# Taking one semaphore wait out of GpSimd's queue in a two-layer graph kernel

## The chip, the cores and the metric

The kernel runs on one core of a Trainium2 chip. A time is device time in microseconds (us) of that core. The kernel before was run three times on its own, and one execution was recorded by the hardware profiler.

## The reference

The inputs are x (2048 x 256) and an adjacency matrix adj (2048 x 2048), with small weights. Two layers follow one another, each behind a layer norm:

```python
h = jnp.maximum(_layernorm(x), 0.0)
# layer 0: attention over adj, plus a graph convolution, gated
hW     = h @ W_sa
e      = where(adj != 0, exp(-leaky_relu(s_left[:, None] + s_right[None, :], 0.01)), 0)
x_a    = (e / (sum(e, 1) + 1e-5)) @ hW
x_b    = adj @ (h @ W_gcnb) + b_gcnb
x      = x + sigmoid(gate_a * x_a + gate_b * x_b)
# layer 1: attention inside the windows given by ptr
h      = jnp.maximum(_layernorm(x), 0.0)
scores = (where(mask, q @ k.T * scale, 0) + adj + adj) * where(mask, 1, -1e6)
x      = x + (softmax(scores) * mask) @ v
```

Here s_left and s_right are products of hW with the two halves of a_sa, the gates are sigmoids of products with gate weights, and mask says whether two rows are in the same graph of ptr.

## The kernel before

Each engine has its own instruction stream, written by hand, and the streams are tied together by semaphores alone. Nothing reorders them: an instruction that waits holds everything behind it on its engine. The rows of x are 16 tiles of 128 rows (NT = 16), loaded and normalised in four groups of four (CT = 4).

The kernel has a prelude (0 to about 57 us), a main loop over four column chunks of the adjacency (to about 198 us) in which TensorE works without a break, and a software-pipelined turn per tile for the second layer (to 251 us). The change is in the prelude, which runs like this.

- **Layer norm.** VectorE takes the moments of a group of x tiles (`moments(g)`: bn_stats L1013, bn_aggr L1016, variance plus epsilon L1018). GpSimd raises that to the power -0.5 (`inv_deviation(g)`, L467). VectorE makes the shift (L1023, `shift(g)`), ScalarE makes h (L521), TensorE turns it (L730), and ScalarE and VectorE take turns at keeping hT (L526, L1029).
- **Norms of the weights.** ScalarE sums squares of W_sa, W_gcnb and the gate weights (L547), TensorE sums them over the partitions (L762), VectorE keeps them (L1056), GpSimd takes the power -0.5 (L472), and VectorE scales the three weight tiles in place with it: three tensor_scalar instructions of one line, L1071, on w_b (512 elements a partition), w_b's gate columns (4) and w_sa (512). They add 1 each to `w_scaled`. Ahead of them VectorE multiplies w_sa by a_sa (four instructions of L1062) and makes the shift of group 1 (L1023).
- **First products.** TensorE turns the first four tiles of h, multiplies Wq by Wk (L769), waits for `w_scaled` to be 3 (L772), and then goes through the 16 tiles in pairs: `times_weights` (L744, four 128x262 fp32 products as eight passes a pair), turning the next pair (L730), and `spread_s` (L756). For each tile ScalarE keeps the high half of the product (L532), and VectorE runs `keep_tile`: a copy of four columns (L1036), the low half (L1037), and a diagonal matrix ident * s for `spread_s` (L1043, tensor_scalar, 128 elements). Behind the first two tiles VectorE takes the moments of group 2, and behind tile 5 those of group 3.
- **Comparison with ptr.** GpSimd made a row of indices in the place of s_row (iota, L461) and compares it with ptr (L480, `cmp_ptr`, 33 partitions x 2048, fp32 in, bf16 out, in the place of e_hi). ScalarE waits for `cmp_made` before it overwrites s_row (L540), and TensorE uses cmp_ptr later (L823, L832).

GpSimd's order in the prelude is: constants and iota, power for group 0 (L467), power of the weight norms (L472), power for group 1, comparison L480, power for groups 2 and 3, a memset (L482), and then x_in + 0.5 of the first chunk (L488, 128 x 1024 fp32).

Of the kernel before, what the change touches and what calls it, by code (L numbers as in the profile page):

```python
# [44 lines left out]
def two_graph_layers(nc, x, adj, adj_t, W_sa, a_sa, W_gcnb, b_gcnb, gate_w, gate_b, ptr,  # L45
# [16 lines left out]
    with ExitStack() as ctx:  # L62
# [3 lines left out]
        def sem(name):  # L66
            return ctx.enter_context(nc.semaphore(name))
# [143 lines left out]
        w_scaled = sem("w_scaled")  # L211
# [117 lines left out]
        def apart(eng):  # L329


            eng.sem_inc(passed, 1)
# [118 lines left out]
        @block.gpsimd  # L451
        def _(eng):

            eng.memset(ident[:, :], 0.0).then_inc(consts_made, 1)
            eng.memset(ones[:, :], 1.0).then_inc(consts_made, 1)
            eng.memset(ones_b[:, :], 1.0).then_inc(consts_made, 1)
            eng.memset(half_neg[:, :], -0.5).then_inc(consts_made, 1)
            eng.wait_ge(consts_made, 4)
            eng.affine_select(out=ident[:, :], in_=ident[:, :], compare_op=ALU.not_equal, fill=1.0, base=0,
                              pattern=[[-1, P]], channel_multiplier=1).then_inc(consts_made, 1)  # L460
            eng.iota(iota_n, pattern=[[1, N]], base=0, channel_multiplier=0,  # L461
                     allow_small_or_imprecise_dtypes=True).then_inc(iota_made, 1)


            def inv_deviation(g):
                eng.wait_ge(var_made, g + 1)
                eng.tensor_tensor(rstd[:, CT * g:CT * g + CT], var_e[:, CT * g:CT * g + CT],  # L467
                                  half_neg[:, CT * g:CT * g + CT], ALU.pow).then_inc(rstd_made, 1)

            inv_deviation(0)  # L470
            eng.wait_ge(norm_made, 1)
            eng.tensor_tensor(norm_inv[:, :], norm_sq[:, :], half_neg[:, 0:3], ALU.pow).then_inc(inv_made, 1)  # L472
            for g in range(1, CT):
                inv_deviation(g)
                if g == 1:

                    eng.wait_ge(iota_made, 1)
                    eng.wait_ge(ptr_made, 1)
                    eng.wait_ge(w_scaled, 3)
                    eng.tensor_scalar(cmp_ptr, iota_n, ptr_f[:, :], None, ALU.is_ge).then_inc(cmp_made, 1)  # L480

            eng.memset(hb16[:, :, 0, D + 2], 1.0).then_inc(consts_made, 1)  # L482


            def add_half(k):
                eng.wait_ge(x_read, 16 * (k + 1))
                apart(eng)
                eng.tensor_scalar(x_in[:, :, :], x_in[:, :, :], 0.5, None, ALU.add).then_inc(half_ready, 1)  # L488

            def inv_deviations(k):  # L490
                eng.wait_ge(mvb_ready, CT * (k + 1))
                apart(eng)
                eng.tensor_scalar(veb[:, :], mvb[:, :, 1], LN_EPS, None, ALU.add).then_inc(ve_ready, 1)  # L493
                eng.wait_ge(ve_ready, k + 1)
                eng.tensor_tensor(rs_all[:, bass.ds(CT * k, CT)], veb[:, :], half_neg[:, 0:CT], ALU.pow) \
                   .then_inc(rs_ready, 1)

            with eng.Fori(0, NC) as k:
                add_half(k)
                inv_deviations(k)  # L500
# [958 lines left out]
```

## Time and profile before

| | us |
|---|---|
| median of the runs (3, from 257.07 to 257.37) | 257.07 |
| profiled execution, its own time | 257.07 |
| its span, first to last instruction | 255.3 |
| outside the span | 1.77 |
| TensorE busy with products | 237.5 (93%) |
| VectorE busy | 195.1 (76%) |
| ScalarE busy | 149.1 (58%) |
| GpSimd busy | 31.9 (12%) |

A timeline row gives the start, the duration, the engine (PE is TensorE's products, PEld its weight loads, DVE VectorE, ACT ScalarE, POOL GpSimd), the line, the operation, out<-in, the shape of one and the count, and in brackets the idle time of the engine just before it and what ended that. Rows of one line that follow each other are merged: then the duration is that of all of them. The chain of waits is followed back from the last instruction and told in order of time. The engines' queue order is the program's, so that a row that starts late held all that stand behind it.

### The profile page before, as it was taken

The numbers are of one execution on the slowest core, as the hardware profiler recorded it, in microseconds if no ns is written. First come the engines' busy times: TensorE is split into PE (matmuls) and PEld (weight loads), VectorE is DVE, ScalarE is ACT, GpSimd is POOL, SyncE is SP. The second block draws the span as 40 slices with busy tenths as digits, with TensorE's granted clock in tenths as the row PEclk, the third lists the DMA queues.
The fourth block names the chain that finished last, engine by engine and source line by source line (L and its number), as shares of the span: only waits on it lengthen the run. The fifth ranks groups of instructions, "written<-read, shape, count | busy, mean of one in ns | idle before, by whom it ended". The sixth has DMA issues, their size and how long they took to land.

```text
span 255.3 us, 5927 instructions
## 1 busy us (share of the span) xinstructions
PE 237.5 (93%) x1861; PEld 207.2 (81%) x1861; DVE 195.1 (76%) x521; ACT 149.1 (58%) x316; POOL 31.9 (12%) x29
## 2 busy tenths in 40 slices
PE   0499999999999999999999999999999899999982
PEld 0487898978888888888888888888888789999970
DVE  0868875369999749689789698797793598778883
ACT  2645754358974857704985535896131767777741
POOL 4472600000000000006000051000070010000000
PEclk9999999999999999999999999999999999999997
DMA  6999259700000980023940020000110001111112
GB/s 185 350 352 387 87 190 389 220 27 1 3 0 3 332 328 0 3 70 120 392 160 0 0 82 0 0 0 0 45 37 1 0 1 44 41 41 41 41 62 68
DMA packets 19966, 26.19 MB, mean 103 GB/s; under 512 B 1900, under 2 KB 11628, under 8 KB 19948
## 3 DMA queue, kind: packets, MB, share of 16 engines
q1 hardware_dynamic: 18800, 25.43, 28.5%
q10 hardware_dynamic: 1148, 0.53, 0.9%
q8 instruction: 9, 0.15, 0.2%
q14 instruction: 9, 0.07, 0.1%
HBM read 23.86 MB, written 2.10 MB: 102 GB/s over the span
## 4 chain that ended last, share of the span: by engine, by line
PE 83%; DVE 7%; ACT 3%; DMA 2%; issue 2%; POOL 1%; DVEq 0%; ACTq 0%
PE bank L845 22%; PE bank L862 11%; PE bank L864 11%; PE bank L860 11%; PE bank L787 5%; PE bank L927 4%; PE bank L913 4%; PE bank L744 3%; PE bank L936 2%; PE bank L945 2%; DMA adjt<-in_x 2%; DVE st L1013 2%; PE bank L769 1%; ACT adjt L521 1%; PE bank L730 1%
## 5 line engine op out<-in xcount | busy, mean ns | idle before, releaser
L862 PE MATMUL bank<-hd,e_hi 128*128 128x257 f16 x256 | 70.2, 274 | 0.0
L860 PE MATMUL bank<-hd,e_hi 128*128 128x257 f16 x256 | 69.7, 272 | 0.0
L864 PE MATMUL bank<-hd,e_lo 128*128 128x257 f16 x256 | 69.4, 271 | 0.0
L845 PE MATMUL bank<-hb,adjt 128*128 128x259 f16 (+1 forms) x512 | 59.0, 273 | 0.0
L845 PEld LDWEIGHTS bank<-hb,adjt 128*128 128x128 bf16 x512 | 49.7, 97 | 7.6 <-issue 0.4
L607 ACT ACTIVATE e_hi<-e_mask 128x1024 f16<-128x1024 f32 x32 | 33.8, 1059 | 35.3 <-DVE e_mask L1142 31.1
L1149 DVE SCALAR_TENSOR_TENSOR e_lo<-e_mask,e_hi 128x1024 f16<-128x1024 f32 x32 | 40.5, 1294 | 3.2 <-ACT e_hi L607 2.9
L597 ACT ACTIVATE e_raw<-s_row,nbias 128x512 f32 (+1 forms) x64 | 40.8, 707 | 1.2 <-issue 0.5
L1142 DVE SCALAR_TENSOR_TENSOR e_mask<-e_raw,adjt 128x1024 f32<-128x1024 f32 x32 | 37.9, 1223 | 4.4 <-ACT e_raw L597 3.3
L864 PEld LDWEIGHTS bank<-hd,e_lo 128*128 128x128 f16 x256 | 25.2, 98 | 3.3
L860 PEld LDWEIGHTS bank<-hd,e_hi 128*128 128x128 f16 x256 | 24.5, 96 | 3.9
L862 PEld LDWEIGHTS bank<-hd,e_hi 128*128 128x128 f16 x256 | 24.6, 96 | 3.5
L493 POOL TENSOR_SCALAR veb<-mvb 128x4 f32<-128x4 f32 x4 | 0.9, 225 | 162.4 <-DVE mvb L1217 162.4
L913 PE MATMUL bank<-e_mask,w_qk 128*128 128x128 f32 x128 | 16.9, 275 | 0.0
L927 PE MATMUL bank<-w_v,e_mask 128*128 128x257 f32 x64 | 16.5, 381 | 0.0
L744 PE MATMUL bank<-w_b,x_all 128*128 128x262 f32 x64 | 15.7, 388 | 0.0
L787 PE MATMUL bank<-w_sa,x_all 128*128 128x256 f32 x64 | 15.7, 388 | 0.0
L913 PEld LDWEIGHTS bank<-e_mask,w_qk 128*128 128x128 f32 x128 | 15.6, 192 | 0.0
L1113 DVE SCALAR_TENSOR_TENSOR hd<-bank,dp_s,hd 128x256 f16<-128x256 f32 x16 | 7.5, 482 | 7.7 <-ACT hd L576 7.7
L744 PEld LDWEIGHTS bank<-w_b,x_all 128*128 128x128 f32 x64 | 11.9, 195 | 1.8
L521 ACT ACTIVATE adjt<-adjt,ln_b,rstd 128x256 f32<-128x256 f32 x16 | 8.6, 590 | 6.9 <-DVE ln_b L1023 4.9
L787 PEld LDWEIGHTS bank<-w_sa,x_all 128*128 128x128 f32 x64 | 11.5, 190 | 1.3
(136 smaller groups left out, 339.4 us busy)
## 6 DMA issues: line engine op xcount, KB each, us to landing
adjt<-in_adj_t SPq DMA_DIRECT2D x16, 1024.0 KB, 10.0
adjt<-in_x SPq DMA_DIRECT2D x4, 512.0 KB, 7.5
x_in<-in_x SPq DMA_DIRECT2D x4, 512.0 KB, 3.5
out<-e_mask SPq DMA_DIRECT2D x16, 128.0 KB, 1.7
diag<-in_adj SPq DMA_DIRECT2D x16, 64.0 KB, 4.0
w_sa<-in_L_gnn_W_sa ACTq DMA_DIRECT2D x1, 256.0 KB, 4.8
w_b<-in_L_gnn_W_gcnb SPq DMA_DIRECT2D x1, 256.0 KB, 5.2
e_mask<-in_L_gnn_Wq SPq DMA_DIRECT2D x1, 256.0 KB, 7.6
```

Of the source, the lines that this page charges most:

```text
L597: ins = eng.activation(e_raw[:, q * PW + n * CW:q * PW + (n + 1) * CW], s_row[:, bass.ds(k * CW, CW)], ACT.Exp, scale=SLOPE - 1.0, bias=nb ...
L607: eng.activation(e_hi[:, slot * PW:(slot + 1) * PW], e_mask[:, q * PW:(q + 1) * PW], ACT.Copy, scale=E_SCALE).then_inc(hi_ready, 1)
L744: mm = eng.matmul(bank[2 + t % 4][:, 0:D + 6], hT[:, kk, t * P:(t + 1) * P], w_b[:, kk, :], start=(kk == 0), stop=(kk == KT - 1))
L787: mm = eng.matmul(bank[2 + t % 4][:, 0:D], hT[:, kk, t * P:(t + 1) * P], w_sa[:, kk, :], start=(kk == 0), stop=(kk == KT - 1))
L845: mm = eng.matmul(bank[4 + r][:, 0:cols], adjt_b[:, bass.ds(2 * word + 1, P, 2)], hb16[:, j, part, 0:cols], start=(j == 0 and part == 0), ...
L860: eng.matmul(bank[r][:, 0:D + 1], high, hd16[:, j, 0, 0:D + 1], start=(j == 0), stop=False, skip_group_check=True)
L862: eng.matmul(bank[r][:, 0:D + 1], high, hd16[:, j, 1, 0:D + 1], start=False, stop=False, skip_group_check=True)
L864: mm = eng.matmul(bank[r][:, 0:D + 1], low, hd16[:, j, 0, 0:D + 1], start=False, stop=(j == NT - 1), skip_group_check=True)
L913: mm = eng.matmul(G_T[:, c * P:(c + 1) * P], w_qk[:, kk, c * P:(c + 1) * P], h1T[:, q, kk * P:(kk + 1) * P], start=(kk == 0), stop=(kk == ...
L927: mm = eng.matmul(V[q][:, 0:D + 1], h1T[:, q, kk * P:(kk + 1) * P], w_v[:, kk, :], start=(kk == 0), stop=(kk == KT - 1))
L1142: eng.scalar_tensor_tensor(out=e_mask[:, q * PW:(q + 1) * PW], in0=e_raw[:, q * PW:(q + 1) * PW], scalar=1.0, in1=adjt[:, bass.ds((k % 2) ...
L1149: eng.scalar_tensor_tensor(out=e_lo[:, slot * PW:(slot + 1) * PW], in0=e_mask[:, q * PW:(q + 1) * PW], scalar=E_SCALE, in1=e_hi[:, slot * ...
```

## The change

One of three waits in front of the comparison on GpSimd is taken out. The comparison had waited until the index row was made, until ptr was converted, and until VectorE had scaled all three weight tiles; now it waits for the first two alone. No instruction is added or moved on any engine, and lines behind it have a number lower by one.

```diff
                 if g == 1:
 
                     eng.wait_ge(iota_made, 1)
                     eng.wait_ge(ptr_made, 1)
-                    eng.wait_ge(w_scaled, 3)
                     eng.tensor_scalar(cmp_ptr, iota_n, ptr_f[:, :], None, ALU.is_ge).then_inc(cmp_made, 1)
```

## Rows read from the trace of the kernel before

**Rows 1.** The page: busy time of each engine, and the chain's shares by engine.
```profile
PE 237.5 (93%) x1861; PEld 207.2 (81%) x1861; DVE 195.1 (76%) x521; ACT 149.1 (58%) x316; POOL 31.9 (12%) x29
...
PE 83%; DVE 7%; ACT 3%; DMA 2%; issue 2%; POOL 1%; DVEq 0%; ACTq 0%
```

**Rows 2.** Chain of waits in order of time: start, us, engine, tile, line.
```profile
12.38 3.41 PE bank L769 x8
...
18.28 1.35 DVE hc L1036
...
30.09 0.66 PE bank L730 x4
```

**Rows 3.** Timeline of GpSimd, 0 to 32 us (columns as told above).
```profile
11.41 1.14 POOL L467 TENSOR_TENSOR rstd<-var_e,half_neg 128x4 f32<-128x4 f32 x1 [0.95 <-DVE var_e L1018]
14.07 5.44 POOL L480 TENSOR_SCALAR e_hi<-s_row,ptr_f 33x2048 bf16<-33x2048 f32 x1 [1.51 <-DVE w_sa L1071]
...
28.66 0.27 POOL L482 MEMSET hb<- 128x16 f16 x1
29.07 2.78 POOL L488 TENSOR_SCALAR x_in<-x_in 128x1024 f32<-128x1024 f32 x1
```

**Rows 4.** Timeline of VectorE, 8 to 40 us.
```profile
12.65 0.16 DVE L1023 SCALAR_TENSOR_TENSOR ln_b<-mv,rstd 128x4 f32<-128x4 f32 x1
12.83 0.63 DVE L1071 TENSOR_SCALAR w_b<-w_b,norm_inv 128x512 f32<-128x512 f32 x2
13.37 0.48 DVE L1071 TENSOR_SCALAR w_sa<-w_sa,norm_inv 128x512 f32<-128x512 f32 x1
...
17.47 0.42 DVE L1037 SCALAR_TENSOR_TENSOR hb<-bank,hb 128x258 f16<-128x258 f32 x1
17.80 1.79 DVE L1043 TENSOR_SCALAR e_raw<-ident,hc 128x128 f32<-128x128 f32 x1
...
18.36 1.24 DVE L1037 SCALAR_TENSOR_TENSOR hb<-bank,hb 128x258 f16<-128x258 f32 x1
19.65 0.29 DVE L1043 TENSOR_SCALAR e_raw<-ident,hc 128x128 f32<-128x128 f32 x1
19.86 1.40 DVE L1013 BATCH_NORM_STATS2 st<-adjt 128x6 f32<-128x256 f32 x4
...
30.82 1.11 DVE L1043 TENSOR_SCALAR e_raw<-ident,hc 128x128 f32<-128x128 f32 x1
```

**Rows 5.** Groups by shape, VectorE, 8 to 33 us: count, busy us, mean ns.
```profile
L1071 DVE TENSOR_SCALAR w_b<-w_b,norm_inv 128x512 f32<-128x512 f32 x1 | 0.5, 490 | 0.0
```

**Rows 6.** Timeline of ScalarE, 0 to 60 us: the first use of s_row.
```profile
26.97 0.59 ACT L540 ACTIVATE s_row<-bank 128x512 f32<-128x512 f32 x1
```

**Rows 7.** Timeline, all engines, 116 to 116.9 us.
```profile
116.32 2.79 POOL L488 TENSOR_SCALAR x_in<-x_in 128x1024 f32<-128x1024 f32 x1
116.46 1.99 DVE L1149 SCALAR_TENSOR_TENSOR e_lo<-e_mask,e_hi 128x1024 f16<-128x1024 f32 x1
```

**Rows 8.** Two lines by themselves: duration ns, minimum/median/maximum.
```profile
L1149 DVE SCALAR_TENSOR_TENSOR e_lo<-e_mask,e_hi x32: 1212/1226/1990, 61.8 to 189.1; 128x1024 f16<-128x1024 f32 x32
...
L495 POOL TENSOR_TENSOR rs_all<-veb,half_neg x4: 1037/1744/1753, 114.5 to 209.7; 128x4 f32 x4
```

**Rows 9.** Timeline of TensorE, 0 to 75 us.
```profile
12.17 3.62 PE L769 MATMUL bank<-e_lo,e_mask 128*128 128x256 f32 x8
15.58 2.17 PE L744 MATMUL bank<-w_b,x_all 128*128 128x262 f32 x8
...
40.57 1.99 PE L787 MATMUL bank<-w_sa,x_all 128*128 128x256 f32 x8
```

**Rows 10.** Stretches of 1 us: busy us of five engines, PEclk, DMA share, GB/s.
```profile
249.00:250.00 1.00, 0.37 (x2) 0.00 (x0) 0.66 (x4) 0.68 (x3) 0.00 (x0) 1.00 0.03 8
...
251.00:252.00 1.00, 0.71 (x2) 0.30 (x2) 0.26 (x2) 0.00 (x0) 0.00 (x0) 0.78 0.10 36
252.00:253.00 1.00, 0.00 (x0) 0.00 (x0) 0.23 (x1) 0.00 (x0) 0.00 (x0) 0.50 0.28 96
```

## The prediction, made before the changed kernel was run

> **What bounds the kernel now.** I read the page first: TensorE is busy for 93% of the span and carries 83% of the chain that ended last [rows 1]. From about 30 us on the chain is nearly only TensorE's own work [rows 2], so time that is lost or won before that point goes to the end almost whole. Behind it nothing has room to give: the main loop has no gap on TensorE. So the whole question is the prelude, and there I read GpSimd's timeline, then VectorE's.
>
> The wait that goes is real. GpSimd's power for group 1 ends at 11.41 + 1.14 = 12.55, and the comparison L480 starts at 14.07, with 1.51 us idle put down to L1071 [rows 3]. It then runs 5.44 us, to 19.51.
>
> Who needs its result? The first is ScalarE's L540 at 26.97 [rows 6], 7.5 us after the comparison's end. So an earlier result is worth nothing by itself.
>
> What matters is who is disturbed while it runs. L1043 on VectorE takes 0.29 at 19.65, but the one at 17.80 takes 1.79 and ends at 19.59, 0.08 behind the comparison's end [rows 3, 4]. The same again at 30.82: 1.11 us, to 31.93, 0.08 behind the end of GpSimd's L488 (29.07 + 2.78 = 31.85). L1037, which also ran under the comparison at 17.47, takes an ordinary 0.42. L1043 is a tensor_scalar from SBUF to SBUF. So this form is held until a long GpSimd instruction is over, and one with a PSUM input is not. The chain goes through the first of these stalls (DVE hc L1036, 1.35 us from 18.28, which stood behind L1043) [rows 2].
>
> L1071 is of the very form that is held: tensor_scalar, fp32, SBUF to SBUF, with a scalar per partition. The wait that is taken out is what kept the comparison behind it.
>
> **The change part by part.**
>
> *The comparison starts earlier.* Its other two waits have long been met. Between GpSimd instructions with met waits the gap is 0.14 us (L482 ends at 28.93, L488 starts at 29.07) [rows 3], so it starts at 12.55 + 0.14 = 12.69, and in any case between 12.5 and 12.8, and ends at 12.69 + 5.44 = 18.13. VectorE's first L1071 started at 12.83 because L1023 ended at 12.81 [rows 4]. GpSimd is first by about 0.14 us.
>
> *L1071 is held.* The first ends at 18.13 + 0.08 = 18.21. The other two take from the end of the first (12.83 + 0.49 = 13.32 [rows 5]) to 13.85 [rows 4], 0.53 us. So w_scaled is 3 at 18.74 and no longer at 13.85. Held behind it on VectorE: keep_hT(1) (L1029), w_qk (L1075) and then keep_tile. None of these waits for anything that is late by itself.
>
> *TensorE.* It was busy with L769 until 12.38 + 3.41 = 15.79 [rows 2], which hid the scaling until then; the cover is 15.79 - 13.85 = 1.94 us, and the new delay of 18.74 - 13.85 = 4.89 is larger. The first L744 starts at about 18.84: +3.05 us. ScalarE's hb_high waits for those products, VectorE's keep_tile for both, so all move by the same.
>
> *The old stall goes.* With the comparison over at 18.13, L1043 of the first tile (now at about 20.8) is free. In the trace it held back the second tile: its L1037 starts at 18.36, its L1043 would start 0.33 later (as 17.47 to 17.80) and L1013 0.21 after that (as 19.65 to 19.86), at 18.90. L1013 started at 19.86 [rows 4]. So 0.96 us comes back: -0.96. From L1013 the moments, the power, the shift and ScalarE's h follow in a row, and TensorE waits for them. The second stall (30.82) moves with GpSimd's L488 and was off the chain; it stays as it is.
>
> *TensorE's clock.* The trace shows L769 at 3.62 us for eight passes of 256 columns, and L787 at 1.99 for the same count and shape [rows 9]: at 12 to 16 us TensorE ran at its lower level, 1.2 GHz, and by L744 at 15.58 (2.17 for eight) nearly all at 2.4 GHz. At the end of the kernel the granted clock falls to half in the stretch 251 to 252, behind a stretch in which TensorE had 0.37 us of work in 1 us [rows 10]. After the change a gap of 3.05 us without any product stands directly behind L769, where there was none. So the lower level will most likely hold, or come back, for the first L744. All eight passes of the first pair slower is 3.62 - 1.99 = 1.63; none slower is 0. The second tile's sum, which L1013 stands behind, needs all eight. I take three quarters, +1.2, since the trace's own gap at the end was smaller and had that effect, and some of the eight may fall at the higher level. Later pairs at the lower level have slack against VectorE's chain for the most part; I allow +0.6 more at the far end.
>
> *A rule weighed.* L1149 on VectorE has two SBUF inputs. At 116.46, 0.14 us behind the start of L488 on GpSimd, it took 1.99 us, 0.78 more than a usual one, and was over before L488 was (119.11) [rows 7, 8]. The Trainium skill, in SBUF — State Buffer, Who interferes with whom, says that VectorE and GpSimd share one pair of ports as an exclusive lock, and that an instruction with two SBUF inputs or in a two-port mode fully blocks until the one that issued first is finished. For L1043 the trace agrees (1.79 and 1.11, both to GpSimd's end). For L1149 it does not: by the rule it would have ended behind 119.11. By the rule the sum is as mine; by L1149's figure the hold on L1071 would be short.
>
> *Sum.* +3.05 - 0.96 + 1.2 = +3.3. Against the profiled execution's 257.07 (span 255.3 and 1.77 around it, and the same as the median of the runs) that is 260.4 us.
>
> **The rivals.**
>
> *A: held, but the clock stays high.* The first pair runs at 2.4 GHz. +3.05 - 0.96 = +2.1: 259.2. For it: the gap is a single one, and L769 was dense. Against: the clock was low throughout L769, and the end of the trace shows it falling on less.
>
> *B: VectorE is not held, or gets in first: the other side.* The margin is 0.14 us at 12.8. GpSimd's L495 took 1.74 in three of four cases and 1.04 in the one with VectorE idle enough [rows 8], so GpSimd can be the one that waits. Were L1071 to run at 12.83 as before, or to slip in after a short hold as L1149 did (0.78 us, so w_scaled at 14.6, still under L769's 15.79), TensorE would lose nothing, and the comparison would end somewhere from 18.1 to 19.3, taking 0.2 to 0.96 off the old stall. That gives 256.1 to 256.9. It decides where w_scaled comes before 15.79. Against it: L1043 at 30.82 was held, 1.75 us into L488, right to its end, so a short hold would only bring L1071 to a point where the trace shows it is held anyhow. The skill's same section says that issue order decides who blocks; by that B needs VectorE to be first, which gives B's time.
>
> *C: nothing changes.* The hold exists but is shorter than TensorE's cover of 1.94 us, and the stall at L1043 stays. 257.0. It needs the same as B.
>
> *D: the lower clock lasts several pairs.* Each further pair of eight at the lower level is up to +1.63, part of it under VectorE's chain: 261.2 to 262.5.
>
> **How the numbers follow.** Forecast (held, lower clock for most of the first pair, 259.8 to 261.1): 0.50. A: 0.25. B: 0.10. C: 0.06. D: 0.09. The range takes in the forecast, A with its uncertainty of the start (258.7), and the near end of D (261.5), and leaves out B, C and most of D. About 0.2% (0.5 us) is what a measurement of this kernel can tell from no change. Faster by more than that is most of B, 0.08; within it the rest of B and C, 0.08; slower 0.84.
>
> **What would show it.** GpSimd's comparison at 12.5 to 12.8 with about 5.4 us; the first L1071 at 12.8 with about 5.4 us instead of 0.49, ending 0.1 behind the comparison; the first L744 at 18.6 to 19.0 with about 3 us idle ahead, put down to VectorE; no L1043 over 0.3 before 25 us; L1013 of group 2 at 22 to 23.5 instead of 19.86; first L744 group of eight at 2.0 (A) or 3 to 3.6 (forecast); everything from 35 us on shifted by one constant. The prediction is wrong if L1071 keeps its 0.49 us (B), or if TensorE's gap has the size told but the prelude's end has not moved by it, which would mean slack that I did not see.

## The result, and the profile after

| | before | changed |
|---|---|---|
| median of 4 runs, us | 257.07 (256.97 to 257.37) | 261.10 (260.64 to 261.25) |
| ratio, with its 95% interval | | 1.0152 (1.0137 to 1.0168) |
| span of the profiled execution | 255.3 | 259.7 |

The change costs 4.0 us by the medians and 4.4 by the spans. The page of the changed kernel shows no engine with more instructions; VectorE is busy for 4.1 us more, which is time that it spent held inside instructions, and GpSimd for 1.5 us more. Three rows of the changed kernel's page (the second is the granted clock in 40 slices, in tenths):

```profile
PE 238.0 (92%) x1861; PEld 207.9 (80%) x1861; DVE 199.2 (77%) x521; ACT 149.0 (57%) x316; POOL 33.4 (13%) x29
...
PEclk9986999999999999999999999999999999999997
...
PE 81%; DVE 8%; ACT 3%; issue 2%; POOL 0%; DVEq 0%; ACTq 0%
```

All lines behind the edit are one lower than before: L479 is the comparison, L1061 the products of w_sa and a_sa, L1070 the scaling, L1042 the old L1043, L1012 the moments, L743 the products. GpSimd's timeline of the changed kernel, 8 to 36 us, answers to [rows 3]:

```profile
11.41 1.01 POOL L467 TENSOR_TENSOR rstd<-var_e,half_neg 128x4 f32<-128x4 f32 x1 [0.94 <-DVE var_e L1017]
12.41 5.95 POOL L479 TENSOR_SCALAR e_hi<-s_row,ptr_f 33x2048 bf16<-33x2048 f32 x1
```

The comparison starts 1.66 us earlier and ends at 18.36. VectorE's timeline, 10 to 36 us, answers to [rows 4]:

```profile
12.01 0.42 DVE L1061 CUSTOM_DVE_ANT_0 e_lo<-w_sa,a_row 128x256 f32<-128x256 f32 x1 [0.68 <-DMA w_b<-in_gate_w]
...
12.71 0.42 DVE L1061 CUSTOM_DVE_ANT_0 e_lo<-w_sa,a_row 128x256 f32<-128x256 f32 x1
13.05 0.08 DVE L1061 DVE_READ_ACCUMULATOR2_ANT w_b<- 128x1 f32 x1
13.05 3.86 DVE L1061 CUSTOM_DVE_ANT_0 e_lo<-w_sa,a_row 128x256 f32<-128x256 f32 x1
16.84 0.08 DVE L1061 DVE_READ_ACCUMULATOR2_ANT w_b<- 128x1 f32 x1
16.84 0.15 DVE L1022 SCALAR_TENSOR_TENSOR ln_b<-mv,rstd 128x4 f32<-128x4 f32 x1
17.02 1.76 DVE L1070 TENSOR_SCALAR w_b<-w_b,norm_inv 128x512 f32<-128x512 f32 x2
18.69 0.48 DVE L1070 TENSOR_SCALAR w_sa<-w_sa,norm_inv 128x512 f32<-128x512 f32 x1
...
22.27 0.28 DVE L1042 TENSOR_SCALAR e_raw<-ident,hc 128x128 f32<-128x128 f32 x1
...
24.21 1.40 DVE L1012 BATCH_NORM_STATS2 st<-adjt 128x6 f32<-128x256 f32 x4
```

Two instructions are held one after the other. The fourth L1061 takes 3.86 us where its neighbour takes 0.42, and then the first L1070 waits for the comparison's end. That an L1061 stands under the comparison at all is partly the doing of a DMA: the first of the four waited 0.68 us for the gate weights and started at 12.01, where it had started at 11.27 before. Between the two held ones the shift L1022, four elements with two inputs in SBUF, ran in its usual 0.15 us at 16.84, with 1.5 us of the comparison still to come. The scaling is done at 18.69 + 0.48 = 19.17, before at 13.85 [rows 4]. No L1042 is held any more (0.28). The moments of group 2 start at 24.21, before at 19.86: 4.35 late, and that delay reaches the end. TensorE's timeline, 8 to 60 us, answers to [rows 9]:

```profile
12.11 2.63 PE L768 MATMUL bank<-e_lo,e_mask 128*128 128x256 f32 x8
19.22 3.86 PE L743 MATMUL bank<-w_b,x_all 128*128 128x262 f32 x8 [4.48 <-DVE w_sa L1070]
22.87 1.06 PE L729 MATMUL bank<-ident,adjt 128*128 128x128 f32 x4
23.73 2.00 PE L743 MATMUL bank<-w_b,x_all 128*128 128x262 f32 x8
```

TensorE stands for 4.48 us, from 14.74 on, and the row puts that down to the scaling of w_sa; then the first pair takes 3.86 us where the next takes 2.00. The same stretches by the granted clock (us, busy us of PE, PEld, DVE, ACT and POOL, PEclk, DMA share, GB/s):

```profile
14.00:17.00 3.00, 0.74 (x4) 0.31 (x2) 3.00 (x3) 0.00 (x0) 3.00 (x1) 1.00 0.95 352
17.00:20.00 3.00, 0.78 (x2) 0.68 (x3) 2.98 (x5) 1.09 (x2) 1.36 (x1) 0.50 1.05 393
20.00:23.00 3.00, 3.00 (x9) 2.20 (x8) 1.05 (x4) 0.39 (x1) 0.00 (x0) 0.50 1.06 389
23.00:24.00 1.00, 1.00 (x6) 0.98 (x5) 0.40 (x2) 0.42 (x2) 0.00 (x0) 0.58 1.05 385
24.00:28.00 4.00, 4.00 (x24) 3.54 (x23) 3.67 (x21) 2.71 (x7) 1.03 (x1) 1.00 0.75 272
```

The granted clock was at its upper level (1.00, 2.4 GHz) until 17, fell to half (0.50, 1.2 GHz) within TensorE's gap, and came back between 23 and 24, when the first pair was through.

### The profile page after: what moved, and what is told of

Same layout as the page of the kernel before. It is cut to its first block, busy times and chain, and to the rows that moved or that the text cites. A ratio compares the mean times of both kernels' runs of the same rounds, so it can differ in the third digit from the quotient of the medians.

```text
span 259.7 us, 5927 instructions
## 1 busy us (share of the span) xinstructions
PE 238.0 (92%) x1861; PEld 207.9 (80%) x1861; DVE 199.2 (77%) x521; ACT 149.0 (57%) x316; POOL 33.4 (13%) x29
## 4 chain that ended last, share of the span: by engine, by line
PE 81%; DVE 8%; ACT 3%; issue 2%; POOL 0%; DVEq 0%; ACTq 0%
PE bank L844 22%; PE bank L861 11%; PE bank L863 11%; PE bank L859 11%; PE bank L786 5%; PE bank L926 4%; PE bank L912 4%; PE bank L743 4%; PE bank L935 2%; PE bank L944 2%; DVE e_lo L1061 2%; PE bank L903 1%; DVE st L1012 1%; ACT adjt L520 1%; PE bank L920 1%
## 5 line engine op out<-in xcount | busy, mean ns | idle before, releaser
L492 POOL TENSOR_SCALAR veb<-mvb 128x4 f32<-128x4 f32 x4 | 2.0, 497 | 161.3 <-DVE mvb L1216 161.3
L743 PE MATMUL bank<-w_b,x_all 128*128 128x262 f32 x64 | 17.5, 420 | 4.5 <-DVE w_sa L1070 4.5
L743 PEld LDWEIGHTS bank<-w_b,x_all 128*128 128x128 f32 x64 | 12.8, 211 | 6.8 <-DVE w_sa L1070 4.9
```

The lines of the kernel that those rows point to most:

```text
L743: mm = eng.matmul(bank[2 + t % 4][:, 0:D + 6], hT[:, kk, t * P:(t + 1) * P], w_b[:, kk, :], start=(kk == 0), stop=(kk == KT - 1))
```

## The experiments

Each ratio is against the kernel before on the same chip. Its median beside them was 257.45 us for the gap filled with 24 passes, the two early parts and the comparison behind L1062; 257.23 for the gap filled with 16 passes, the scaling on ScalarE, the late comparison at its good place and the late x_in + 0.5; and 257.56 for the changed kernel again and the late comparison at the bad place. Line numbers in rows are those of the kernel run. SBUF is the memory that all engines work from, PSUM the one in which TensorE leaves its products.

**Theory 1**: while GpSimd's comparison runs it holds VectorE's instructions whose operands lie wholly in SBUF, and TensorE pays for that with the gap and with a lower clock behind it. **Rivals**: the clock has no part; the early start costs by itself; VectorE gets in first; only L1071 or only large instructions are held.

### The changed kernel again

No edit.

> The changed kernel once more, beside the kernel before on this chip, so that the runs around it have their own reference: 260.6 to 261.3. By theory 1 the instruction that is held may be another (the fourth L1062 or an L1071, as the DMA of the gate weights lands), and the first L744 still starts between 18.6 and 19.3.

261.29 us, ratio 1.0150 (1.0125 to 1.0175). Its VectorE timeline shows another victim:

```profile
12.53 0.42 DVE L1061 CUSTOM_DVE_ANT_0 e_lo<-w_sa,a_row 128x256 f32<-128x256 f32 x1
...
12.87 3.59 DVE L1022 SCALAR_TENSOR_TENSOR ln_b<-mv,rstd 128x4 f32<-128x4 f32 x1
```

All four L1061 pass, and the shift of 4 elements behind them is held for 3.59 us. I had named the fourth product and the scaling (L1062 and L1071 by the numbers of before) as the candidates, and the first to be held was neither. The first L743 starts at 19.03, in the expected band, and the time is the same within 0.2 us: whoever is held first, the scaling behind it waits for the comparison's end.

### Filling TensorE's gap

```diff
             mm.then_inc(qk_summed, 1)
+            eng.wait_ge(norm_made, 1)
+            for again in range(3):
+                for c in range(KT):
+                    for kk in range(KT):
+                        eng.matmul(bank[7][:, c * D:(c + 1) * D], wq[:, kk, c * P:(c + 1) * P],
+                                   wk[:, kk, :], start=(kk == 0), stop=(kk == KT - 1))
             eng.wait_ge(w_scaled, 3)
```

> The changed kernel with TensorE kept busy behind L769: the same eight passes are run three times more into bank 7, which is free there, before the wait for w_scaled. The output is the same. Theory 1 (VectorE is held by the comparison, and the gap then costs TensorE its clock): the hold and the start of the first L744 stay as in the changed kernel (about 19.2 us in its trace), but the granted clock does not fall, the first L744 group takes about 2.0 us and not 3.86, and 1.6 to 2.0 us come back: 259.1 to 259.5. Rival (the clock has no part, the whole loss is the wait): 261.1 as the changed kernel, or more if the added passes reach past the hold.

260.64 us (259.79 to 261.22), ratio 1.0101 (1.0047 to 1.0155): 1.1 us above the band, and its interval reaches that of the changed kernel, so this run decides nothing by its time. The added passes ran until 20.3, past the scaling at 18.57, so part of what the clock gave back went into waiting for them. Hence the same with 16 passes (`range(2)`):

> As the run that filled TensorE's gap, with 16 passes and not 24, since the 24 reached past the hold (20.3 us, w_scaled at 18.6). Theory 1 (hold, and the clock behind it): the passes end at about 18.4, the first L744 group starts at 18.6 to 18.8 and takes 1.9 to 2.3 us, and L1013 of group 2 comes at about 21.7, 2.4 us earlier than in the changed kernel: 258.6 to 259.3. Rival (the clock has no part): 261.

259.89 us, ratio 1.0103 (1.0076 to 1.0131), 0.6 us above the band, and 1.2 us below what the changed kernel's ratio of 1.0150 makes of this chip's 257.23 (261.1). TensorE's timeline of this kernel:

```profile
12.18 3.62 PE L768 MATMUL bank<-e_lo,e_mask 128*128 128x256 f32 x8
15.59 3.71 PE L775 MATMUL bank<-e_lo,e_mask 128*128 128x256 f32 x16
19.14 1.93 PE L743 MATMUL bank<-w_b,x_all 128*128 128x262 f32 x8
```

The first pair starts as late as in the changed kernel (19.14 against 19.22) and takes 1.93 us, half of 3.86. The granted clock there was 1.00 (columns as above):

```profile
19.00:21.00 2.00, 2.00 (x11) 1.67 (x10) 1.31 (x4) 0.39 (x1) 0.00 (x0) 1.00 1.05 386
```

The moments of group 2 stand at 22.20 (L1018 there), 1.13 us behind the end of the pair, exactly as in the changed kernel (24.21 against 19.22 + 3.86 = 23.08). So in the profiles the clock is worth 1.93 us. The times give 1.2: these passes too reach 0.3 us past the scaling (18.82), and the profiled execution, 259.46 us, was the fastest of the four; the rest of the difference is not explained. The rival without the clock is out: the same eight passes took half as long at the upper clock.

### Part of the comparison early

```diff
-                    eng.tensor_scalar(cmp_ptr, iota_n, ptr_f[:, :], None, ALU.is_ge).then_inc(cmp_made, 1)
+                    eng.tensor_scalar(cmp_ptr[:, 0:1024], iota_n[:, 0:1024], ptr_f[:, :], None, ALU.is_ge) \
+                       .then_inc(cmp_made, 1)
+                    eng.wait_ge(w_scaled, 3)
+                    eng.tensor_scalar(cmp_ptr[:, 1024:N], iota_n[:, 1024:N], ptr_f[:, :], None, ALU.is_ge) \
+                       .then_inc(cmp_made, 1)
```

Who waits for cmp_made now waits for 2.

> The comparison in two halves: the first 1024 of 2048 columns start without the wait for w_scaled, as in the changed kernel, the other 1024 keep it. Theory 1 (what is held is held until the early instruction is over): the early half takes about 2.8 to 3.3 us from 12.4, ends by 15.7, w_scaled comes at about 16.4 and the first L744 at 16.5, 0.7 late; the second half ends where the comparison of the kernel before ended (19.3 to 19.5), so the stall at L1043 is still there and covers most of it: 257.1 to 257.9. Rival (starting early costs by itself, whatever its length, by order or by a late DMA): about 261.

255.95 us, ratio 0.9938 (0.9918 to 0.9958). The rival (about 261) is out, and my own band was missed on the good side. GpSimd's timeline of it:

```profile
11.84 3.26 POOL L479 TENSOR_SCALAR e_hi<-s_row,ptr_f 33x1024 bf16<-33x1024 f32 x1
15.49 2.84 POOL L482 TENSOR_SCALAR e_hi<-s_row,ptr_f 33x1024 bf16<-33x1024 f32 x1 [0.39 <-DVE w_sa L1074]
```

The early half ends at 15.10, the scaling at 15.39, and TensorE loses 0.93 us. But the second half is over at 18.33, 1.2 us before the comparison of the kernel before (19.51; 0.6 us of that because this profile has everything from 11 us on that much earlier), and the stall of L1043 shrinks from 1.79 to 0.87.

With 1536 of the 2048 columns early, otherwise the same edit:

> As the run with 1024 early columns, with 1536 of 2048 early. Theory 1: the early part takes 4.1 to 4.6 us, ends at about 17.0, w_scaled at 17.7, the first L744 at 17.8 with about 2 us of gap before it; with the clock kept 258.3, with the clock fallen up to 259.8. Rival (by the start alone): 261, the same as for 1024 columns.

258.69 us, ratio 1.0040 (1.0016 to 1.0063), within the band. The delay grows with the length of the early part: from the comparison's start to the end of the scaling it is 3.55, 5.72 and 6.76 us for 1024, 1536 and 2048 columns. The three are not one hold of three lengths, though. Here the gate weights landed late, the first of the four products was the one held, and the other three and the scaling followed behind it:

```profile
12.13 3.31 DVE L1065 CUSTOM_DVE_ANT_0 e_lo<-w_sa,a_row 128x256 f32<-128x256 f32 x1 [1.34 <-DMA w_b<-in_gate_w]
```

TensorE stood 2.89 us and its clock fell too (the first pair took 3.43 us). This profile is of the slowest of the ten executions (260.01 us). In the four from 259.36 to 260.01 us the mean granted clock was 0.982 to 0.983, in the six from 257.99 to 258.91 it was 0.986 to 0.991.

### The comparison behind L1062, but not behind the scaling

```diff
-                    eng.wait_ge(w_scaled, 3)
+                    eng.wait_ge(w_made, 2 * KT)
```

> The comparison waits for the four products of w_sa and a_sa (L1062) and no longer for the scaling: it cannot start under L1062, and races with the two instructions behind them (the shift L1023 and the first L1071). The wait line is replaced, so the numbers are those of the kernel before. Theory 1 as I had it for the change: GpSimd gets in at 12.9 to 13.0, the first L1071 is held to its end at about 18.4, w_scaled 19.0, first L744 at 19.1, lower clock for the first pair: 260.5 to 261.3. Rival (VectorE's L1071 is there first and GpSimd is the one that waits; only the products L1062 were exposed in the changed kernel): L1071 keeps 0.49 us, time 256.6 to 257.3.

261.40 us, ratio 1.0140 (1.0091 to 1.0189), the time of theory 1 (0.1 above its band). But on the way the rival was right for one instruction. GpSimd's comparison, and VectorE's groups by shape, 12.7 to 19.2 us (count, busy us, mean ns):

```profile
13.11 5.67 POOL L480 TENSOR_SCALAR e_hi<-s_row,ptr_f 33x2048 bf16<-33x2048 f32 x1 [1.28 <-DVE w_b L1062]
```

```profile
L1071 DVE TENSOR_SCALAR w_b<-w_b,norm_inv 128x4 f32<-128x4 f32 x1 | 5.4, 5419 | 0.0
L1071 DVE TENSOR_SCALAR w_sa<-w_sa,norm_inv 128x512 f32<-128x512 f32 x1 | 2.1, 2079 | 0.0
L1071 DVE TENSOR_SCALAR w_b<-w_b,norm_inv 128x512 f32<-128x512 f32 x1 | 0.5, 489 | 0.0
```

The first L1071 started at 12.98, 0.13 ahead of the comparison, and kept its 0.49 us; GpSimd took 0.23 more than its 5.44. The second, of four elements, came next and was held for 5.42 us. Being first saves one instruction, not the three that TensorE waits for.

### The scaling on ScalarE

```diff
-            for side, weights in ((1, w_b[:, :, 0:D]), (2, w_b[:, :, D:D + 2]), (0, w_sa[:, :, :])):
-                eng.tensor_scalar(weights, weights, norm_inv[:, side:side + 1], None, ALU.mult) \
-                   .then_inc(w_scaled, 1)
...
+            for side, weights in ((1, w_b[:, :, 0:D]), (2, w_b[:, :, D:D + 2]), (0, w_sa[:, :, :])):
+                eng.activation(weights, weights, ACT.Copy, scale=norm_inv[:, side:side + 1]) \
+                   .then_inc(w_scaled, 1)
```

The added lines stand in ScalarE's stream behind keep_hT(0), with the same three waits; GpSimd waits for the four L1062.

> The changed kernel with the three scalings taken from VectorE to ScalarE (activation copies with a scale), and the comparison waiting for the four L1062, so that neither L1062 nor the scalings stand on VectorE while it runs. Theory 1 (only VectorE's instructions are held): ScalarE does the scaling in 1.5 us from 12.9 without being held, w_scaled at 14.6, the first L744 where it was before, the comparison over at about 18.5, the stall at L1043 1 us shorter than in the kernel before: 256.0 to 257.0. Rival (the comparison, or ptr's early read, disturbs ScalarE or TensorE too, or the loss is the early comparison in any place): 258 or more.

256.08 us, ratio 0.9945 (0.9929 to 0.9961), within the band. ScalarE's timeline and GpSimd's:

```profile
13.45 0.91 ACT L558 ACTIVATE w_b<-w_b,norm_inv 128x512 f32<-128x512 f32 x2 [1.52 <-DVE w_b L1068]
14.27 0.71 ACT L558 ACTIVATE w_sa<-w_sa,norm_inv 128x512 f32<-128x512 f32 x1
```

```profile
13.59 5.44 POOL L480 TENSOR_SCALAR e_hi<-s_row,ptr_f 33x2048 bf16<-33x2048 f32 x1 [1.27 <-DVE w_b L1068]
```

The scaling of w_sa ran under the comparison at 14.27 for 0.71 us, and TensorE had no gap. So the early comparison is harmless if nobody on VectorE whom TensorE needs stands beside it. The stall of L1043 stayed (1.99), since this comparison ran to 19.03, 0.5 us less far than in the kernel before.

### The comparison late, at a good place and a bad one

```diff
-        iota_n = s_row[0:NP, :]
+        iota_n = diag[0:NP, :]
...
+            eng.wait_ge(cmp_made, 1)
             with eng.Fori(0, NT) as i:
                 eng.dma_start(diag[:, bass.ds(i * P, P)],
...
+            def compare():
+                eng.wait_ge(iota_made, 1)
+                eng.wait_ge(ptr_made, 1)
+                eng.wait_ge(dp_scaled, 1)
+                eng.tensor_scalar(cmp_ptr, iota_n, ptr_f[:, :], None, ALU.is_ge).then_inc(cmp_made, 1)
+
+            compare()
             with eng.Fori(0, NC) as k:
                 add_half(k)
```

The early comparison and its waits are taken out, and ScalarE's wait for it with them.

> The comparison put late instead: its row of indices lies in diag's place, and it waits for dp_scaled (41.6 us), behind the last L1043, beside TensorE's products with W_sa, where VectorE has only instructions with a PSUM input; x_in + 0.5 stands behind it in GpSimd's order and moves too. Theory 1: no L1043 is held at 17.8 or 30.8, L1013 of group 2 comes 1 us earlier, and 0.9 to 1.2 us come off the kernel before: 256.0 to 256.6. Rival (the stall at 17.8 was covered by TensorE, or the late comparison runs past L823 at 47): the same time as before or up to 1 us more.

255.73 us, ratio 0.9943 (0.9925 to 0.9961), 0.3 us below the band and level with the scaling on ScalarE (0.9945) and the 1024 early columns (0.9938). On VectorE no L1043 is held, and the moments of group 2 start at 18.54, 1.13 us behind the end of the first pair (17.41), where the kernel before needed 2.11 (19.86 - 17.75, the end of its pair [rows 9]). In this pair of profiles the old stall was worth 0.98 us on the path. The median came down by 1.5; the run with x_in + 0.5 late, further down, shows where more can come from.

The bad place: `eng.wait_ge(s_diag_made, NT)` in place of the wait for dp_scaled.

> As the late comparison, but released by the last L1043 (s_diag_made, about 37.3 us) and not by dp_scaled, so that it runs from 37.4 to 43 over VectorE's small SBUF instructions of the factors (L1098, L1105, and L1108 on 16 elements, at 40.1), for which ScalarE and TensorE wait. Theory 1: L1108 or one ahead of it is held to the comparison's end at about 43, TensorE stands for up to 2.5 us behind L787, with its clock lower behind that: 257.5 to 259.5, 2 to 4 us above the late comparison at its better place. Rival (such small instructions slip past, only the large ones are held): 255.5 to 256.2, as there.

259.35 us, ratio 1.0085 (1.0050 to 1.0120), within the band and 3.6 us above the good place. VectorE's timeline and TensorE's:

```profile
39.31 0.15 DVE L1105 TENSOR_SCALAR rm<-rm 128x1 f32<-128x1 f32 x1
39.85 2.92 DVE L1108 TENSOR_SCALAR dp_s<-dp 128x16 f32<-128x16 f32 x1 [0.39 <-ACT dp L571]
```

```profile
43.85 1.13 PE L787 MATMUL bank<-w_sa,x_all 128*128 128x256 f32 x4 [2.51 <-DVE hd L1113]
```

L1108 has 16 elements a partition and took 0.17 us at the good place; here it ends at 42.77, 0.03 behind the comparison (37.27 + 5.47 = 42.74). The hold has been moved to a place and an instruction that have nothing to do with the change. That only large ones are held is out. But L1105, a tensor_scalar from SBUF to SBUF on one element a partition, ran under the same comparison in 0.15 us, as at the good place, so not every instruction of this form is held. The executions lie in two groups, 258.1 to 258.6 us with a mean granted clock of 0.996, and 260.1 to 260.9 with 0.981 to 0.984. The profile is one of the first and shows no fall of the clock behind the 2.51 us; in the second the clock did fall, by the means, and where it fell no profile shows.

### x_in + 0.5 late

```diff
                 eng.wait_ge(x_read, 16 * (k + 1))
+                eng.wait_ge(dp_scaled, 1)
```

> The kernel before with only x_in + 0.5 (L488, 29 us) put behind dp_scaled (41.6 us). The second stall (L1043 at 30.8, 0.8 us) goes. Theory 1: that stall is covered by TensorE's own work, so the time is that of the kernel before, within 0.3 us. Rival (it was on the path): 0.5 to 0.8 us less.

257.36 us, ratio 1.0004 (0.9992 to 1.0016). The second stall, 0.8 us of L1043 at 30.8, was covered. VectorE's timeline of this run shows the first stall larger than before (the added wait moves the numbers by one, and L1044 is the old L1043):

```profile
16.00 3.56 DVE L1044 TENSOR_SCALAR e_raw<-ident,hc 128x128 f32<-128x128 f32 x1
```

TensorE was through with the first pair at 15.95 here, 1.8 us earlier than in the profile of before (17.75), and yet the moments of group 2 start at 19.83, where they had started at 19.86. So the comparison's end at 19.5 sets that point, and whatever TensorE gains ahead of it in one execution or another is lost in the stall. Without the stall such a gain can come through; that this is the 0.5 us which the late comparison won beyond the 0.98 fits, and is not shown.

## Why the prediction was right, and where it was not

The direction, the mechanism and the range held: 260.4 was predicted, 261.10 measured, the range ended at 261.5. The price of the clock was too small and rested on a misreading of the trace. Step by step:

- **Bound and cover.** Right. Nobody used the earlier result, and what the prelude lost came out at the end: 4.35 us at the moments of group 2, 4.4 in the span.
- **Start and length of the comparison.** Mis-sized by little, and in two ways that partly cancel: it started at 12.41 and not 12.69, and took 5.95 us and not 5.44. End 18.36 against 18.13. The 0.5 us more is most likely GpSimd's own wait for the L1061 that were under way (one started at 12.36); with the scaling on ScalarE, where no instruction with two SBUF inputs was under way at its start, it took 5.44.
- **L1071 is held.** It was, but as the first one only where 16 passes were added (5.50 us from 12.80); in both profiles of the change another was held before it. I had GpSimd start only just before L1071 and did not ask who else stood there; L1062 and L1023 have two SBUF inputs, and in the changed kernel's profile the DMA of the gate weights had pushed them further under the comparison. I had read L1149, a row of just that kind, as a reason for a short hold on L1071. The rows of the runs fit one pattern that makes it none. Taking an instruction's ordinary length off its end gives the time at which it got going, an estimate: the L1061 held in the changed kernel at 16.91 - 0.42 = 16.49, the shift in its second profile at 16.46 - 0.16 = 16.30, L1149 at 118.45 - 1.23 = 117.22 [rows 7, 8]. That is 1.87, 1.87 and 1.89 us ahead of the end of GpSimd's instruction. L1149 lost little because GpSimd's instruction beside it was only 2.79 us long, and it was not of L1071's form. One row does not fit: the product held in the run with 1536 early columns got going at 15.02, 1.01 ahead. For the sum it did not matter.
- **End of the first L1071.** I let it end 0.08 us behind the comparison, as L1043 did. It has 512 elements and not 128, and ended at 17.02 + 1.63 = 18.65, 0.29 behind. With the comparison's end that makes the start of the first pair 15.79 + 3.43 and not + 3.05.
- **TensorE's idle time.** About 3 us predicted, 4.48 measured, and the cost is not larger for it: in the changed kernel L768 was through at 14.74 and not at 15.79, as its passes went from 0.43 to 0.22 us apart at about 13.7 us and not at 16. Why that point moves between executions (12.9 to 16.0 over the profiles) stays open.
- **The old stall.** -0.96 predicted; -0.98 by the late comparison (2.11 - 1.13).
- **The clock.** The term that was mis-sized: +1.2 predicted, +1.9 measured (from 15.79 the first pair took 1.96 us before, and 3.86 after). I took three quarters of the first pair at the lower level, and it was all of it. The price behind it, 1.63 for eight passes, rests on a misreading. I took L769 for a stretch at the lower level because its passes were slow. The granted clock in that stretch of the kernel before was 1.00 (the fence below; columns as above), though the passes were 0.43 us apart, the same as those of the first pair behind the gap at 0.50. What made them slow no run shows, and so my reason against rival A, that the clock was low throughout L769, falls too. That 1.63 came near the measured 1.90 is luck as far as the rows go. In two further profiles of a gap (1536 columns early; behind L1062) the first pair took 3.43 and 3.86 us.

```profile
12.00:16.00 4.00, 4.00 (x11) 3.20 (x10) 2.60 (x12) 1.12 (x3) 2.49 (x2) 1.00 0.94 319
```

- **The signs.** Three more came out beyond their bands: the first L743 at 19.22 (18.6 to 19.0), its group of eight at 3.86 (3 to 3.6), and the moments of group 2 at 24.21 (22 to 23.5).

The sum with measured terms is 3.43 - 0.98 + 1.90 = 4.35. Rival A (clock kept) is what the filled gap made by force; in the executions of the changed kernel it did not occur (mean granted clock 0.980 to 0.986 in all). Rival B's condition, VectorE first, was met for one instruction of three behind L1062 and brought nothing. C and D did not occur.

## What to carry to other kernels

Before a wait in front of a long GpSimd instruction is dropped, list what VectorE does while it would run. A tensor_scalar from SBUF to SBUF there, even of four elements, can last until GpSimd is done, and an instruction with two SBUF inputs until about 1.9 us before that. A wait that looks needless may be what keeps the two apart. A good place for the GpSimd instruction is a stretch in which VectorE works from PSUM: the late comparison won 0.6% over the kernel before. Where the hold opens a gap on TensorE, look at the granted clock behind it: it fell in the profiles with gaps of 2.89, 4.25, 4.48 and 4.54 us, and not in those with 0.93 and 2.51, though by the means it did fall in four of the eight executions of the kernel with 2.51.

## What was not expected of the hardware

- **Two kinds of hold.** Instructions with two SBUF inputs are done before GpSimd's ends: the L1061 at 16.91 against 18.36, the shift at 12.87 + 3.59 = 16.46 against 12.29 + 5.88 = 18.17. A tensor_scalar from SBUF to SBUF waits to the end itself, to within 0.1 us for the small ones (L1043, L1108). There are two exceptions: L1105 with its one element, and in the run with 1024 early columns one L1043 (L1046 there), which started at 30.24, 0.01 us behind a GpSimd instruction of 2.78 us, and was done at 31.34, 1.67 us ahead of that one's end. Why is open. The Trainium skill, in SBUF — State Buffer, Who interferes with whom, has the loser block fully for the whole instruction of the other. The runs agree for tensor_scalar, but for those two, and on the order deciding (L1071 of 0.49 us, first by 0.13); for two inputs the measured ends, 1.45 and 1.71 us ahead of GpSimd's, decide against it, and so does the shift that ran at 16.84 in 0.15 us.
- **A hold has no size of its own.** An instruction on four elements took 5.42 us, behind L1062.
- **An instruction with one input in PSUM passes.** L1037 kept 0.42 us under the comparison at 17.47 [rows 4] (the next, at 18.36, took 1.24, but it stood behind a held L1043), and four L1113 at the good late place, under the comparison from 40.79 on, took 1.66 us, the same as in the kernel before at 42.13, where GpSimd stood idle.
